# Ordering the last twenty expert tiles by block, and reading the expert outputs back block by block

## The chip, the cores and the metric

One core of one Trainium2 chip. The time is the device time of one execution in microseconds, the median of repeated runs of the same kernel. The profile is of one execution.

## What is computed

One graph layer on 3125 nodes of 256 features: layer norm, a two-layer graph convolution over 50000 edges, a linear attention, and then a mixture of experts (8 experts, two per node). Everything but the last part ends before the changed code. The last part is, cut to what matters:

```python
tokens = layernorm(x)                       # [3125, 256]
probs = softmax(tokens @ router_w.T)        # 8 experts
rw, re = top_k(probs, 2); rw = rw / rw.sum(-1)
combine = zeros((N, 8)).at[arange(N)[:, None], re].set(rw)
out = tokens
for e in range(8):
    h = gelu(tokens @ w1[e] + b1[e])
    y = h @ w2[e] + b2[e]
    out = out + combine[:, e:e + 1] * y
return x + out
```

## The kernel before

The nodes are held in C = 5 blocks of 625 (125 partitions x W = 5 rows each). For each block `router(c)` and `slot_places(c)` pick two experts per token and give each pair a place in an HBM table `expert_slots`, in which every expert has a region that fills in the order of the nodes. GpSimd scatters the token rows there (`spread_block`, ten indirect DMAs per block, L654). The experts then work on tiles of SLOT = 256 places, MOE_TILES = 32 of them. Which expert and which places tile n takes is computed on the chip (`total_read`, `table`, L1177 to L1217) and read into registers from `tab_e` and `tab_r`.

The tiles come in three stages, `STAGE_AT = (0, 7, 12, 32)`: the first 7 can be filled from three blocks, the next 5 from four, and the last 20 need all five blocks. In a stage the tiles go by expert. Before, the table of the last stage is made at t = 6 on VectorE from `totals(2)`, which TensorE computes at t = 5.

Each engine runs a loop over t = -2 to 31:

- SyncE loads tile n into one of X_BUFS = 6 buffers `xs` (L603), once tile n - 6 is used (`gate_ok` and others).
- TensorE at step t transposes tile t + 2 (L1695), projects tile t + 1 up (L1711), tile t down (L1740).
- ScalarE splits and activates (`xT_hi` L1985, `w_now` L1991, `g_sb` L2004, `h_hi` L2007).
- VectorE at step t makes `xT_lo` of tile t + 2 (L1271), `to_row` and `gate` of tile t (L1284, L1286), `h_lo` of tile t + 1 (L1290), and adds the bias and scales the output y of tile t (L1301, L1305). At t = 1 and 6 it makes tables, at t = 2 and 3 it routes block 4, and at t = 8 and 10 it adds the tokens of blocks 3 and 4 onto `acc` (`add_tokens`, L1099).
- GpSimd scatters y with two indirect DMAs per tile into `expert_out` (L665), which has one row per node and choice. Semaphores `returned[t % 6]` count them. At t = 4 it first scatters the token rows of block 4 (ten DMAs).

Behind the loop SyncE waits until all 32 tiles are returned, then reads all of `expert_out` into `back` (ten DMAs of 112 or 13 partitions, L613), and VectorE adds two halves per block onto `acc` (L1319, L1321), upon which SyncE stores the block (L617). SyncE takes its work strictly in program order, and so do the others. `Steps.did` and `Steps.wait` make an engine wait for its own earlier instructions.

Of the kernel before, what the change touches and what calls it, by code (L numbers as in the profile page):

```python
# [14 lines left out]
P = 128  # L15
# [59 lines left out]
MOST = MOE_TILES - STAGE_AT[-2]  # L75
# [32 lines left out]
def gps_layer(nc, x, src, dst, gnn_w1, gnn_b1, gnn_w2, gnn_b2, w_qkv, mem_kv, w_out, b_out, g_out,  # L108
              g_pre, router_w, moe_w1, moe_b1, moe_w2, moe_b2, out):
    ctx = ExitStack()  # L110
    with ctx:
# [156 lines left out]
        with ExitStack() as st:  # L268
# [14 lines left out]
            with ExitStack() as last:  # L283
                back = sb("back", [P, C, 2, W * DIM], F32, last)
# [4 lines left out]
            sb("before_rows", [P, HOT_BYTES + 2 * COUNTS_BYTES - 4 * EXPERTS * 2 * DIM * 4 - 3 * 2 * DIM * 4 + 352], mybir.dt.uint8, st)  # L289
            rows = sb("rows", [P, C, W, ROW], F32, st)  # L290
# [6 lines left out]
            passed = sb("passed", [P, EXPERTS], BF16, st)  # L297
# [13 lines left out]
            upto = sb("upto", [1, EXPERTS, EXPERTS], F32, st)  # L311
            tiles_f = sb("tiles_f", [1, EXPERTS], F32, st)
            tiles_i = sb("tiles_i", [1, EXPERTS], I32, st)
            tiles_n = sb("tiles_n", [1, EXPERTS], F32, st)
            tiles_new = sb("tiles_new", [1, EXPERTS], F32, st)
            tiles_sq = sb("tiles_sq", [1, EXPERTS, EXPERTS], F32, st)
            tiles_end = sb("tiles_end", [1, EXPERTS], F32, st)
            tiles_step = sb("tiles_step", [1, EXPERTS], F32, st)
            taken = sb("taken", [1, EXPERTS], F32, st)
            given = sb("given", [1, EXPERTS + 1], F32, st)  # L320
            past_e = sb("past_e", [1, MOST, EXPERTS], F32, st)
            past_n = sb("past_n", [1, MOST, EXPERTS], F32, st)
            tile_e = sb("tile_e", [1, MOST], F32, st)
            tile_n = sb("tile_n", [1, MOST], F32, st)
            tile_at_r = sb("tile_at_r", [1, MOST], F32, st)
# [97 lines left out]
        table_ok = sem("table_ok")  # L423
        spread = [sem(f"spread{s}") for s in range(STAGES)]
# [14 lines left out]
        back_in = [sem(f"back_in{c}") for c in range(C)]  # L439
        out_ready = sem("out_ready")  # L440
        acc_tok_ok = sem("acc_tok_ok")
        first_back_ok = sem("first_back_ok")
# [15 lines left out]
        back_ok = [sem(f"back_ok{k}") for k in range(SPILLED)]  # L458
# [17 lines left out]
        def total_of(s):  # L476

            return (psD if s == STAGES - 1 else psC)[0:1, 896:896 + EXPERTS]
# [44 lines left out]
        def _(sp):  # L523
# [55 lines left out]
            for i in range(BUFFERS, CH):  # L579
                k = FIRST_ORDER.index(SECOND_ORDER[i])  # L580
                sp.wait_ge(kept_ok[k], 16)
                sp.wait_ge(summed, SG * (CH + i - BUFFERS + 1))
                sp.dma_start(counts[:, i % BUFFERS].rearrange("p s j -> p (s j)"),
                             kept[k]).then_inc(back_ok[k], 16)
# [3 lines left out]
            for half in range(2):  # L588
                part = slice(EXPERTS // 2 * half, EXPERTS // 2 * half + EXPERTS // 2)
                sp.dma_start(w2_raw[:, part].rearrange("p e k f -> p (e k) f"), moe_w2[part].rearrange("e (k p) f -> p (e k) f", p=P)).then_inc(in_w2[half], 16)  # L590
            for n in range(MOE_TILES):
# [15 lines left out]
            for b in range(Y_BUFS):  # L607
                sp.wait_ge(returned[b], 32 * ((MOE_TILES - b + Y_BUFS - 1) // Y_BUFS))
            back_v = expert_out.rearrange("(j c p m) f -> p c j (m f)", j=2, p=PT, m=W)
# [4 lines left out]
            for c in range(C):  # L614
# [1428 lines left out]
```

## Time and profile before

| | us |
|---|---|
| median of 3 timed runs | 663.09 |
| lowest, highest of these | 656.7, 664.78 |
| the profiled execution's own time | 663.74 |
| its span in the trace | 661.9 |
| TensorE busy in the span | 560.7 (85%) |
| VectorE busy in the span | 495.1 (75%) |
| ScalarE busy in the span | 363.0 (55%) |
| GpSimd busy in the span | 134.5 (20%) |

Durations in the rows below are microseconds from the start of the span. PE is TensorE (PEld its weight loads), DVE is VectorE, ACT ScalarE, POOL GpSimd, SP SyncE; SPq and POOLq are the DMA issues of these two. The granted clock is given as a share of full speed, 2.4 GHz. The loop over the 32 tiles runs from about 497 to 621 us, and what follows it to 661.9 is the reading back, adding and storing.

### The profile page before, as it was taken

The numbers are of one execution on the slowest core, as the hardware profiler recorded it, in microseconds if no ns is written. First come the engines' busy times: TensorE is split into PE (matmuls) and PEld (weight loads), VectorE is DVE, ScalarE is ACT, GpSimd is POOL, SyncE is SP. The second block draws the span as 40 slices with busy tenths as digits, with TensorE's granted clock in tenths as the row PEclk, the third lists the DMA queues.
The fourth block names the chain that finished last, engine by engine and source line by source line (L and its number), as shares of the span: only waits on it lengthen the run. The fifth ranks groups of instructions, "written<-read, shape, count | busy, mean of one in ns | idle before, by whom it ended". The sixth has DMA issues, their size and how long they took to land.

```text
span 661.9 us, 13465 instructions
## 1 busy us (share of the span) xinstructions
PE 560.7 (85%) x4972; PEld 498.9 (75%) x4972; DVE 495.1 (75%) x1120; ACT 363.0 (55%) x654; POOL 134.5 (20%) x132
## 2 busy tenths in 40 slices
PE   1799995999999999998899999999759889999300
PEld 0255554999999999788799999999739779999300
DVE  5873668799999999789879814566766988888444
ACT  4034775677777777124245324446478659999200
POOL 2000000000000000000000000457573477666500
PEclk9888996999999999999899999999878979999855
DMA  6999999197688610001451673726582446453199
GB/s 165 255 284 283 284 216 336 24 334 272 206 266 325 262 41 1 18 1 62 187 218 58 255 303 164 290 60 206 159 264 67 131 124 203 143 155 118 31 252 303
DMA packets 80359, 121.16 MB, mean 183 GB/s; under 512 B 8775, under 2 KB 68972, under 8 KB 78631
## 3 DMA queue, kind: packets, MB, share of 16 engines
q1 hardware_dynamic: 70823, 107.03, 52.4%
q0 software_dynamic: 9472, 13.27, 6.4%
q8 instruction: 41, 0.67, 0.4%
q14 instruction: 23, 0.19, 0.1%
HBM read 50.00 MB, written 72.21 MB: 185 GB/s over the span
## 4 chain that ended last, share of the span: by engine, by line
PE 60%; DVE 21%; ACT 7%; DMA 5%; issue 4%; SPq 1%; POOL 0%; ACTq 0%; POOLq 0%; DVEq 0%
PE psB L1491 20%; PE psC L1379 7%; PE psB L1711 5%; DVE hot L780 4%; DMA back<-expert_out 4%; PE psA L1391 4%; PE psC L1740 4%; PE psC L1491 3%; PE psD L1391 3%; ACT counts L1785 2%; PE psD L1740 2%; PE psD L1559 2%; PE psA L1695 2%; DMA w_raw<-in_L_ffn_w_dram 1%; DVE hs L897 1%
## 5 line engine op out<-in xcount | busy, mean ns | idle before, releaser
L1491 PE MATMUL psB<-hs,counts 125*128 125x256 f16 x1600 | 215.3, 277 | 6.4 <-DVE sum_both L962 3.0
L1491 PEld LDWEIGHTS psB<-hs,counts 125*128 125x128 f16 x1600 | 174.5, 141 | 10.4 <-DVE sum_both L962 3.2
L780 DVE TENSOR_TENSOR hot<-iota_j,places 128x2048 bf16<-128x2048 bf16 x128 | 155.3, 1223 | 29.1 <-PE psA L1391 16.5
L654 POOL DMA_INDIRECT expert_slots<-rows,place x50 | 64.0, 1280 | 71.5 <-issue 54.9
L643 POOL IOTA row_of<- 128x25 f32 x1 | 0.2, 237 | 374.4 <-DVE acc L847 374.4
L1785 ACT CAST counts<-psD 128x1000 f16<-128x1000 f32 x64 | 63.5, 993 | 13.6 <-PE psD L1391 13.6
L1785 ACT CAST counts<-psA 128x1000 f16<-128x1000 f32 x64 | 63.2, 988 | 13.7 <-PE psA L1391 12.9
L1711 PE MATMUL psB<-xT_hi,w_now 128*128 128x256 f32 x256 | 50.2, 299 | 9.1 <-DVE xT_lo L1271 4.0
L1491 PE MATMUL psC<-hs,counts 125*128 125x256 f16 x400 | 53.6, 275 | 0.0
L1379 PE MATMUL psC<-wcat,xnT 128*125 128x512 f32 x100 | 51.5, 640 | 0.9 <-ACT xnT L1763 0.9
L1391 PE MATMUL psA<-hot 128*128 128x125 bf16 x512 | 49.8, 222 | 2.9 <-DVE hot L780 1.5
L1391 PE MATMUL psD<-hot 128*128 128x125 bf16 x512 | 50.0, 222 | 0.9 <-DVE hot L780 0.9
L1391 PEld LDWEIGHTS psA<-hot 128*128 128x128 bf16 x512 | 38.8, 99 | 10.9 <-DVE hot L780 5.9
L1837 ACT ACTIVATE part<-sum_both 128x256 f16<-128x256 f32 (+1 forms) x48 | 18.3, 381 | 50.9 <-DVE sum_both L962 50.9
L1711 PEld LDWEIGHTS psB<-xT_hi,w_now 128*128 128x128 f32 x256 | 38.5, 198 | 10.3 <-issue 8.7
L1391 PEld LDWEIGHTS psD<-hot 128*128 128x128 bf16 x512 | 40.0, 99 | 7.2 <-issue 3.1
L1491 PEld LDWEIGHTS psC<-hs,counts 125*128 125x128 f16 x400 | 44.2, 141 | 0.5
L665 POOL DMA_INDIRECT expert_out<-y_first,to_row x34 | 35.2, 1037 | 28.2 <-DVE y_first L1305 20.8
L1991 ACT CAST w_now<-w_split 128x1024 fp32r x32 | 33.6, 1051 | 4.0 <-issue 3.4
L665 POOL DMA_INDIRECT expert_out<-y_second,to_row x30 | 31.1, 1035 | 15.6 <-DVE y_second L1305 7.6
L1835 ACT COPY sum_both<-psB 128x256 f32<-128x256 f32 x32 | 11.9, 372 | 40.4 <-PE psB L1491 40.3
L1290 DVE TENSOR_TENSOR h_lo<-g_sb,h_hi 128x512 fp32r<-128x512 f32 x32 | 22.1, 691 | 15.9 <-ACT h_hi L2007 15.4
(322 smaller groups left out, 1012.7 us busy)
## 6 DMA issues: line engine op xcount, KB each, us to landing
expert_slots<-zeros SPq DMA_DIRECT2D x16, 1768.0 KB, 17.5
kept_counts<-counts SPq DMA_DIRECT2D x6, 4000.0 KB, 12.9
counts<-kept_counts SPq DMA_DIRECT2D x6, 4000.0 KB, 12.9
xs<-expert_slots SPq DMA_DIRECT2D x32, 272.0 KB, 2.9
back<-expert_out SPq DMA_DIRECT2D x5, 1120.0 KB
out_dram<-acc SPq DMA_DIRECT2D x5, 560.0 KB
acc<-in_x_dram SPq DMA_DIRECT2D x2, 1120.0 KB
w_raw<-in_L_ffn_w_dram SPq DMA_DIRECT2D x1, 2048.0 KB, 11.2
```

The costliest lines, as they stand in the source:

```text
L654: pool.indirect_dma_start(slots[:, :], bass.IndirectOffsetOnAxis(place[0:PT, j, n:n + 1], 0), rows[0:PT, c, d, :], None).then_inc(spread[s ...
L665: pool.indirect_dma_start(expert_out[:, :], bass.IndirectOffsetOnAxis(to_row[:, t % Y_BUFS, q:q + 1], 0), y_of(t)[:, q, :], None, bounds_c ...
L780: v.tensor_tensor(hot[:, slot].rearrange("p g w n s -> p (g w) n s"), iota_j[:, :, :].unsqueeze(1).to_broadcast([P, 2 * pairs, P, PAIR]), ...
L1290: v.tensor_tensor(h_lo[:, n % 2], g_sb[:, n % 2], h_hi[:, n % 2].bitcast(F32), ALU.subtract).then_inc(hidden_low_ok, 1)
L1379: m = pe.matmul(psC[0:PT, 512 * (n % 2):512 * (n % 2) + 512], xnT[:, n % 2, k, :], wcat[:, k, :], start=(k == 0), stop=(k == 1))
L1391: m = pe.matmul(ps[:, bank + KEYS * q:bank + KEYS * q + KEYS], hot[:, slot, pair, 0, :, s], hot[:, slot, pair, 1, 0:KEYS, s], start=True, ...
L1491: m = pe.matmul(sum_bank(g, d), counts5[0:PT, buf, a, d, :], hs2[0:PT, a, :, :].rearrange("p q f -> p (q f)"), start=first, stop=last, ski ...
L1711: m = pe.matmul(psB[:, at:at + SLOT], w1_now[:, n % 2, 1 - a, k, P * h:P * h + P], (xT_hi, xT_lo)[b][:, n % 2, k, :], start=(i == 0 and k ...
L1740: m = pe.matmul(o, (h_hi, h_lo)[a][:, t % 2, k, P * q:P * q + P], (w2_hi, w2_lo)[b][:, bass.ds(e, 1), k, :].rearrange("p a f -> p (a f)"), ...
L1785: act.copy(counts[:, k % BUFFERS, UNIT * u:UNIT * u + UNIT, :].rearrange("p (h s) j -> p h (s j)", h=2), (psA, psD)[unit % 2][:, :].rearra ...
L1837: act.activation(sum_part(0, chunk, g), sum_place(nth, g), ACT.Copy, scale=1.0 / P).then_inc(sums_high_ok, 1)
L1991: act.copy(w1_now[:, n % 2], w1_split[:, :, bass.ds(e, 1), :, :].rearrange("p s a k f -> p s (a k) f")).then_inc(w1_now_ok, 1)
```

## The change

The last stage's 20 tiles are no longer sorted by expert but by the block of their first row, and within a block by expert. With that, a bound that holds for any routing says behind how many tiles all outputs of a block are there: `BACK_AFTER = (22, 25, 25, 27, 32)`. SyncE reads block 0 back after it has issued the load of tile 28, blocks 1 and 2 behind its loop, then stores 0, reads 3, stores 1, reads 4 and stores the rest. `back` shrinks from five buffers to three and now lies where `rows` and `tokT` were. Each block is read with four DMAs (by half j and by 112 or 13 partitions) instead of two. VectorE adds block 0 at t = 28 and 29, and the others behind its loop.

For the order, `passed` (the count of tokens per expert) is kept for every block. `totals(2)` counts all 5 x 8 pairs of block and expert (RUNS = 40) at t = 4, `last_runs` on VectorE (t = 4) turns them into tile numbers, one tile per partition, `tile_rows` on TensorE (t = 6) turns the two columns into rows, and `last_table` (VectorE, t = 6) writes `tab_e` and `tab_r`. To that end the small tiles of `table` have 125 partitions instead of one (not shown; the instructions and the elements per partition are the same, and `MOST` falls from 20 to 7). The diff, cut:

```diff
+def tiles_holding(blocks):
+    given, per_block, worst = STAGE_AT[-2], 2 * PT * W, 0
+    for far in range(EXPERTS + 1):
+        behind = max(0, C - 1 - blocks)
+        more = min(per_block * behind, PT * W * behind * far)
+        for rows in range(0, min(per_block, PT * W * far) * blocks + 1):
+            ahead = min(given, (rows + more) // SLOT) if behind else rows // SLOT
+            worst = max(worst, ahead + (per_block * blocks - rows + (EXPERTS - far) * (SLOT - 1)) // SLOT)
+    return min(worst, MOE_TILES)
+BACK_BUFS = 3
+BACK_AFTER = tuple(tiles_holding(c + 1) for c in range(C))
...
@@ sync
+            def read_back(c):
+                if c == 0:
+                    sp.wait_ge(acc_tok_ok, C)
+                if c >= BACK_BUFS:
+                    sp.wait_ge(out_ready, c - BACK_BUFS + 1)
+                for b in range(Y_BUFS):
+                    sp.wait_ge(returned[b], 32 * len(range(b, BACK_AFTER[c], Y_BUFS)))
+                for j in range(2):
+                    for lo, hi in ((0, 112), (112, PT)):
+                        sp.dma_start(back[lo:hi, c % BACK_BUFS, j], back_v[lo:hi, c, j]).then_inc(last_back_in if c == C - 1 and j else back_in[c], 16)
...
+                if n == BACK_AFTER[0] + X_BUFS:
+                    read_back(0)
-            for b in range(Y_BUFS):
-                sp.wait_ge(returned[b], 32 * ((MOE_TILES - b + Y_BUFS - 1) // Y_BUFS))
-            for c in range(C):
-                for lo, hi in ((0, 112), (112, PT)):
-                    sp.dma_start(back[lo:hi, c], back_v[lo:hi, c]).then_inc(back_in[c], 16)
...
+            read_back(1)
+            read_back(2)
+            store(0)
+            read_back(3)
+            store(1)
+            read_back(4)
+            for c in range(2, C):
+                store(c)
@@ vector
-                v.tensor_tensor(passed[0:PT], passed[0:PT], members[0:PT], ALU.add).then_inc(members_ok, 1)
+                v.tensor_tensor(passed[0:PT, c + 1], passed[0:PT, c], members[0:PT], ALU.add).then_inc(members_ok, 1)
...
+            def last_runs():
+                v.wait_ge(total_used, STAGES)
+                ends = [run_end[0:PT, i] for i in range(2)]
+                st.did(v.tensor_tensor(last_n[0:PT, EXPERTS:].rearrange("p (c e) -> p c e", e=EXPERTS), last_i[0:PT].rearrange("p (c e) -> p c e", e=EXPERTS),
+                                       given[0:PT, 0:EXPERTS].unsqueeze(1).to_broadcast([PT, C, EXPERTS]), ALU.max))
+                st.did(v.tensor_copy(last_n[0:PT, 0:EXPERTS], given[0:PT, 0:EXPERTS]))
+                st.wait()
+                st.did(v.tensor_tensor(ends[0][:, 32:], last_n[0:PT, EXPERTS:], last_n[0:PT, 0:RUNS], ALU.subtract))
+                st.did(v.tensor_tensor(run_step[0:PT, 0:RUNS], last_n[0:PT, 1:RUNS + 1], last_n[0:PT, EXPERTS:RUNS + EXPERTS], ALU.subtract))
+                for i in range(6):
+                    st.wait()
+                    a, b = ends[i % 2], ends[1 - i % 2]
+                    st.did(v.tensor_tensor(b[:, 32:], a[:, 32:], a[:, 32 - (1 << i):32 + RUNS - (1 << i)], ALU.add))
+                st.wait()
+                st.did(v.tensor_scalar(run_past[0:PT], ends[0][:, 32:], ident_col[0:PT], None, ALU.is_le))
+                st.wait()
+                st.did(v.tensor_reduce(run_of[0:PT, 0:1], run_past[0:PT], AX.X, ALU.add))
+                st.did(v.tensor_tensor(run_step[0:PT], run_step[0:PT], run_past[0:PT], ALU.mult))
+                st.wait()
...
+            def last_table():
+                now = slice(STAGE_AT[-2], STAGE_AT[-1])
+                v.wait_ge(tile_row_in, 1)
+                v.tensor_scalar(tab_e[:, now], tile_row(0), EXPERTS - 1.0, None, ALU.min).then_inc(table_ok, 1)
+                v.tensor_scalar(tab_r[:, now], tile_row(1), float(EXPERTS * REGION), None, ALU.min).then_inc(table_ok, 1)
...
+            def add_back(c, j):
+                a = acc_v[0:PT, c]
+                v.wait_ge(acc_tok_ok, c + 1)
+                if c < C - 1:
+                    v.wait_ge(back_in[c], 64)
+                else:
+                    v.wait_ge((back_in[c], last_back_in)[j], 32)
+                if j:
+                    st.wait()
+                    v.tensor_tensor(a, a, back[0:PT, c % BACK_BUFS, 1], ALU.add).then_inc(out_ready, 1)
+                else:
+                    st.did(v.tensor_tensor(a, a, back[0:PT, c % BACK_BUFS, 0], ALU.add))
...
+                if t == 4:
+                    total_read(2)
+                    last_runs()
                 if t == 6:
-                    total_read(2)
-                    table(2)
+                    last_table()
+                if t in (MOE_TILES - 4, MOE_TILES - 3):
+                    add_back(0, t - MOE_TILES + 4)
...
+            for c in range(1, C):
+                for j in range(2):
+                    add_back(c, j)
@@ tensor
+                counted = passed[0:PT, 1:C + 1].rearrange("p c e -> p (c e)") if s == STAGES - 1 else passed[0:PT, STAGE_BLOCKS[s]]
+                pe.matmul(total_of(s), all_ones[0:PT, 0:PT], counted, start=True, stop=True, skip_group_check=True).then_inc(total_in, 1)
...
+            def tile_rows():
+                pe.wait_ge(tile_col_ok, 2)
+                for i in range(2):
+                    m = pe.matmul(tile_row(i), tile_col[0:LAST, i:i + 1], ident[0:LAST, 0:LAST], start=True, stop=True)
+                m.then_inc(tile_row_in, 1)
...
-                if t == 5:
+                if t == 4:
                     totals(2)
...
+                if t == 6:
+                    tile_rows()
...
                     if t == DOWN_WIDE:
-                        pe.wait_ge(total_used, STAGES)
+                        pe.wait_ge(table_ok, 2 * STAGES)
```

The part of `last_runs` left out is eleven more instructions on one or two columns in seven dependent steps (of 21 in all). Two semaphores are merged or dropped elsewhere: `back_ok` into `kept_ok`, and `first_back_ok` into the own-engine wait.

## Rows read from the trace of the kernel before

**Rows 1.** Busy us by stretch: PE, PEld, DVE, ACT, POOL, PEclk, DMA share, GB/s

```profile
545.00:612.00 67.00, 66.14 (x563) 65.93 (x562) 55.79 (x159) 63.09 (x121) 45.09 (x44) 1.00 0.53 158
634.00:652.00 18.00, 0.00 (x0) 0.00 (x0) 11.54 (x8) 0.00 (x0) 0.00 (x0) 0.50 1.03 260
652.00:657.00 5.00, 0.00 (x0) 0.00 (x0) 3.12 (x3) 0.00 (x0) 0.00 (x0) 0.50 0.99 380
```

**Rows 2.** Chain that ended last, in time order: start us, us, what

```profile
604.48 1.40 PE psB L1711 x12
...
607.75 1.41 PE psB L1711 x12
...
623.78 2.11 DMA expert_out<-y_first,to_row
...
630.23 23.91 DMA back<-expert_out
...
655.76 1.49 DVE acc L1321
```

**Rows 3.** Timeline of the tail: start us, us, engine line [idle before]

```profile
625.94 4.73 SPq L613 DMA_DIRECT2D back<-expert_out  x10
634.13 1.49 DVE L1319 TENSOR_TENSOR acc<-acc,back 125x1280 f32<-125x1280 f32 x1 [13.45 <-DMA back<-expert_out]
...
637.18 20.86 SPq L617 DMA_DIRECT2D out_dram<-acc  x10
```

**Rows 4.** DMA issues, KB, median us to landing; windows 484:487 (two), 500:540 (two)

```profile
xs<-expert_slots SPq DMA_DIRECT2D x3, 272.0 KB, 8.4
expert_slots<-rows,place POOLq DMA_INDIRECT x2, 8.6
...
xs<-expert_slots SPq DMA_DIRECT2D x6, 272.0 KB, 3.0
expert_slots<-rows,place POOLq DMA_INDIRECT x10, 3.8
```

**Rows 5.** Timeline: tile 21's second scatter, tile 29's load, tile 29's transposes

```profile
591.95 1.05 POOL L665 DMA_INDIRECT expert_out<-y_second,to_row  x1 [0.30 <-issue]
...
594.35 0.33 SPq L603 DMA_DIRECT2D xs<-expert_slots  x1
...
603.88 0.60 PE L1695 MATMUL psA<-ident,xs 128*128 128x128 f32 x4
```

**Rows 6.** Timeline: a steady VectorE step's idle time; `add_tokens` at t = 10

```profile
604.57 0.69 DVE L1290 TENSOR_TENSOR h_lo<-g_sb,h_hi 128x512 fp32r<-128x512 f32 x1 [0.59 <-ACT h_hi L2007]
...
552.69 1.53 DVE L1099 TENSOR_TENSOR acc<-acc,rows 125x1280 f32<-125x1280 f32 x1
...
554.92 0.47 PE L1711 MATMUL psB<-xT_hi,w_now 128*128 128x256 f32 x2 [0.85 <-issue]
```

**Rows 7.** Timeline at t = 3 and 4: up(5), `passed`, `h_lo` of tile 5

```profile
520.14 0.48 PE L1711 MATMUL psB<-xT_hi,w_now 128*128 128x256 f32 x2
...
521.58 0.17 DVE L1057 TENSOR_TENSOR passed<-passed,members 125x8 bf16<-125x8 bf16 x1
...
524.13 0.69 DVE L1290 TENSOR_TENSOR h_lo<-g_sb,h_hi 128x512 fp32r<-128x512 f32 x1 [0.78 <-ACT h_hi L2007]
```

**Rows 8.** `table(2)` in the timeline, then chain's up-projection, TensorE window (busy, PEclk, DMA, GB/s)

```profile
533.42 0.14 DVE L1180 TENSOR_SCALAR tiles_f<-psD 1x8 f32<-1x8 f32 x1
...
537.08 0.17 DVE L1217 TENSOR_SCALAR tab_r<-tile_at_r 1x20 int32<-1x20 f32 x1
...
537.95 2.90 PE psB L1711 x12
...
538.00:543.00 5.00, 5.00 (x24) 0.50 0.37 117
```

**Rows 9.** Timeline at the loop's end: down(31), and tile 30's first scatter

```profile
617.67 0.75 PE L1740 MATMUL psC<-w_split,h_hi 128*128 x4 [0.64 <-DVE h_lo L1290]
...
619.94 0.97 POOL L665 DMA_INDIRECT expert_out<-y_first,to_row  x1 [0.30 <-issue]
```

More of the change, by code:

```diff
@@ L74 @@
 STAGE_BLOCKS = (C - 2, C - 1, C)
-MOST = MOE_TILES - STAGE_AT[-2]
+MOST = max(STAGE_AT[s + 1] - STAGE_AT[s] for s in range(STAGES - 1))
+LAST = MOE_TILES - STAGE_AT[-2]
+RUNS = C * EXPERTS
+def tiles_holding(blocks):
[9 more added lines that the diff above has]
+BACK_AFTER = tuple(tiles_holding(c + 1) for c in range(C))
 def stage_of(n):
@@ L289, in gps_layer @@
             sb("before_rows", [P, HOT_BYTES + 2 * COUNTS_BYTES - 4 * EXPERTS * 2 * DIM * 4 - 3 * 2 * DIM * 4 + 352], mybir.dt.uint8, st)
+            with ExitStack() as last:
+                back = sb("back", [P, BACK_BUFS, 2, W * DIM], F32, last)
             rows = sb("rows", [P, C, W, ROW], F32, st)
@@ L1202, in table @@
+                st.did(v.tensor_tensor(taken[0:PT], tiles_new[0:PT], tiles_end[0:PT], ALU.subtract))
                 st.wait()
                 st.did(v.tensor_reduce(te_, pe_, AX.X, ALU.add))
[L1204 to L1205 removed]
+                st.did(v.tensor_tensor(pn_, pe_, tiles_step[0:PT, :].unsqueeze(1).to_broadcast([PT, quota, EXPERTS]), ALU.mult))
@@ L1206, in table @@
+                st.did(v.tensor_scalar(taken[0:PT], taken[0:PT], float(quota), 0.0, ALU.add, ALU.max))
                 st.wait()
-                v.tensor_scalar(tab_e[:, now], te_, EXPERTS - 1.0, None, ALU.min).then_inc(table_ok, 1)
+                v.tensor_scalar(tab_e[:, now], te_[0:1], EXPERTS - 1.0, None, ALU.min).then_inc(table_ok, 1)
                 st.did(v.tensor_reduce(tn_, pn_, AX.X, ALU.add))
-                st.did(v.tensor_tensor(taken[:], taken[:], tiles_new[:], ALU.min))
+                st.did(v.tensor_tensor(taken[0:PT], taken[0:PT], tiles_new[0:PT], ALU.min))
@@ L1210, in table @@
                 st.wait()
-                st.did(v.scalar_tensor_tensor(tn_, ident_row[0:1, 0:quota], given[:, 0:1], tn_, ALU.add, ALU.add))
+                st.did(v.scalar_tensor_tensor(tn_, ident_row[0:PT, 0:quota], given[0:PT, 0:1], tn_, ALU.add, ALU.add))
                 st.did(v.tensor_scalar(ta_, te_, float(REGION), None, ALU.mult))
@@ L1214, in table @@
                 st.did(v.scalar_tensor_tensor(ta_, tn_, float(SLOT), ta_, ALU.mult, ALU.add))
-                st.did(v.tensor_tensor(given[:, 0:EXPERTS], given[:, 0:EXPERTS], taken[:], ALU.add))
+                st.did(v.tensor_tensor(given[0:PT, 0:EXPERTS], given[0:PT, 0:EXPERTS], taken[0:PT], ALU.add))
                 st.wait()
-                v.tensor_scalar(tab_r[:, now], ta_, float(EXPERTS * REGION), None, ALU.min).then_inc(table_ok, 1)
+                v.tensor_scalar(tab_r[:, now], ta_[0:1], float(EXPERTS * REGION), None, ALU.min).then_inc(table_ok, 1)
@@ L1617, in totals @@
                     pe.wait_ge(total_used, s)
-                pe.matmul(total_of(s), all_ones[0:PT, 0:1], passed[0:PT, :], start=True, stop=True).then_inc(total_in, 1)
+                counted = passed[0:PT, 1:C + 1].rearrange("p c e -> p (c e)") if s == STAGES - 1 else passed[0:PT, STAGE_BLOCKS[s]]
[5 more added lines that the diff above has]
+                m.then_inc(tile_row_in, 1)
             Q = SLOTS
```

112 lines of the change are left out of this document (64 added, 48 removed).

## Prediction

> **What bounds the kernel now.** I read the windows first [rows 1]. From 545 to 612 us TensorE is busy 66.1 of 67.0 us at full clock: this is the steady part of the expert loop, and no other engine has to be looked at for its pace. One tile starts every 3.27 us (604.48 to 607.75 in the chain of waits [rows 2]). Behind it stands a tail in which no engine but VectorE works, and that for only part of the time, while the DMA engines are full: 260 GB/s from 634 to 652, 380 GB/s from 652 to 657 [rows 1]. The chain tells the order of that tail [rows 2]: the last scatter of expert outputs is issued by GpSimd at 623.78 and lands 2.11 us later, the ten reads of `back` go out from 625.94, the last block is there at 654.1, its second add begins at 655.76 and takes 1.49, and the last store is over at 661.9, that is 4.65 us behind the add. The timeline of the tail shows when the first block is there: 634.13, or 8.2 us behind the first read [rows 3]; the four others follow in 20.0 us, 5.0 each for 1.28 MB (125 x 2 x 1280 x 4 bytes). So the tail of 38 us is 6.4 MB read and 3.2 MB stored, with nothing beside it. The rate of 260 until 652 is the reads alone (1.28 MB in 5.0 us is 256 GB/s) although the first store went out at about 637. SyncE's transfers are thus served in the order of issue, and I use that twice below.
>
> **The tail after the change.** Blocks 0 to 3 (5.1 MB) no longer need the last tile. Block 0 is read inside the loop, 1 and 2 behind 25 tiles, 3 behind 27 tiles and once block 0's buffer is free. Only block 4, 1.28 MB, waits for all 32 tiles. What is then on the path:
>
> - last scatter lands, then read of block 4: 8.2 us by [rows 3]. It is four DMAs now instead of the first two of ten, but 1.9 us of issue (10 took 4.73) lie inside the 5.0 us that the data take.
> - second add 1.49 us. The first (j = 0) waits only for its own half and runs while the other half lands.
> - store of block 4: 4.65 us by [rows 2]. Stores 2 and 3 stand behind the read in the same queue: 1.28 MB at 380 GB/s are 3.4 us, over at about the end of the add, so they add nothing.
>
> The adds of blocks 1 to 3 (six of 1.49, 9 us) run on VectorE from the end of its loop while the last scatter and block 4 are on their way (4.5 + 8.2 us, below). Their cover is thin, some 3 us; block 3 may come only at 630 to 631 and still be added in time.
>
> Of the last scatter's landing one thing is new: a bulk read of SyncE (block 3, issued once block 0 is added at about 621, behind store 0) is in flight beside it. Unloaded it is 2.11 us [rows 2]; the scatters of rows took 3.8 us (median of ten) at moderate DMA load and 8.6 where the 1 MB read of `b2_rows` was in flight [rows 4]. I take 4.5, nearer the lower ones because block 3's data are largely through by then; ends 2.1 and 8.6.
>
> **What is added ahead of it.** Three places in the loop get more work.
>
> 1. *Totals and the new order of the last 20 tiles (t = 4).* `totals(2)` moves from t = 5 to t = 4 in TensorE's program, ahead of up(5). It waits for `members_ok` 5, VectorE's `passed`, which ends at 521.75 [rows 7]; up(5) started at 520.14. So TensorE stops for about 1.9 us. Behind up(5) wait ScalarE's gelu and VectorE's `h_lo`, which already idled 0.78 us for it; ScalarE did its `w1_now` copy until 522.5 in any case, so by my replay up(5) ends 1.9 later and `h_lo` comes 0.9 later. On VectorE `table(2)`, 20 instructions from 533.42 to 537.25 (3.83 us, 0.19 each) [rows 8], gives way to `total_read`, `last_runs` and `last_table`: 1 + 21 + 2 = 24, at 0.19 each 4.6 us, +0.8. They work on 125 partitions instead of one and on at most 40 elements, which sets no other price. The tiny matmuls `tile_rows` at t = 6 wait for VectorE's t = 4, which up(7) needs anyway: nothing. In sum +1.7, of which I expect 0.5 back: before, TensorE restarted from the table at half clock and the up-projection of a tile took 2.90 us instead of 1.40 [rows 8, 2]; the new pause (t = 5 to 6, some 3.8 us) will bring the same drop, but lies where each tile has more slack. I take +1.2; ends -1.5 (no drop this time) and +4 (a second one). SyncE's loads of tile 12 on do not wait for the table but for block 4's rows scattered at t = 4 to 8, which is unchanged.
>
> 2. *Block 0's read inside SyncE's loop (n = 28).* SyncE waits there for 22 tiles returned. Tile 21's second scatter is issued at 591.95 [rows 5], landing 2.1 to 3.8 later, so the reads go out at 594.1 to 595.8 and take 1.9 us of issue. Behind them on the queue are the loads of tiles 29, 30, 31. Tile 29's was issued at 594.35; now it comes at about 596.5 and behind 1.28 MB. TensorE wants it at 603.88 [rows 5]. The nearest row is tile 3's load behind `b2_rows` (1.05 MB): 8.4 us instead of 3.0 [rows 4]. That gives 604.9 and, with 1.28 MB instead of 1.05 and a loop at half load, 603.5 to 606.5: a stop of 0 to 3 us. I take 1.5. Tiles 30 and 31 land about 1 us apart and are wanted 3.3 us apart: no more.
>
> 3. *Adds of block 0 on VectorE (t = 28, 29).* Each is 1.49 us in a step that leaves 0.59 us idle [rows 6]. The same kind of add at t = 10 made TensorE stop 0.85 us [rows 6]. Replayed: `h_lo`(30) 1.1 late, `h_lo`(31) 2.5 late; TensorE already waited 0.64 for that [rows 9], so y(31) is 2.5 late. GpSimd, however, was behind: it issues a scatter each 1.28 us from 619.94 to 623.78 without waiting for VectorE [rows 2, 9], so its last one moves from 623.78 to only 625.35: +1.6. Ends +1 and +2.5.
>
> Adds, three buffers, wider small tiles and the merged semaphores have no other price: the `back` buffer lies on `rows` and `tokT`, last used at t = 10.
>
> **The sum.** 623.78 + 1.2 + 1.5 + 1.6 = 628.1 (last scatter issued); + 4.5 = 632.6; + 8.2 = 640.8; + 1.5 = 642.3; + 4.65 = 646.9. Against the span of 661.9 this is -15.0. The profiled execution took 663.74, the median of the three timed runs is 663.09: 648.1, say 648.
>
> The reads' price can be set against a page. From the rows a block costs 5.0 us. The Trainium skill (DMA: Bandwidth & Descriptors, Specifications) gives about 358 GB/s of HBM bandwidth for a core, by which a block would take 3.6 us and the time be 1.4 us shorter, an estimate; the trace disagrees, at 256 GB/s.
>
> **The rivals.**
>
> *Lean tail.* The last scatter meets an idle queue and lands in 2.1, the load of tile 29 is in time and the clock drop is milder: -2.4 - 1.5 - 1.2 = 643. For it: block 3's read may be done at 629. Against it: it needs three things at once.
>
> *The last scatter is held up by bulk transfers.* If it lands in 8.6 [rows 4] instead of 4.5, or the load of tile 29 comes 5 us late for the same reason, the time is 652. For it: the row with 8.6. The Trainium skill (DMA: Bandwidth & Descriptors, Queues, rings and completion order) says that the semaphore's write lands only after every earlier write of the same DMA engine, across its queues; by that rule the scatter's signal would wait for all of block 3 that is ahead of it. Only the slow rows above agree so far.
>
> *No overlap.* The change doesn't do what it says: scatters lag so that blocks 1 to 3 are still read behind the last tile. Then only block 0's 5.0 us are gained and 4.3 paid: 662. Against it: GpSimd was less than one tile behind VectorE at t = 21 [rows 5].
>
> *Slower: the clock stays low.* If TensorE, after the stop for the totals or for tile 29, ran on at the lower level (1.2 of 2.4 GHz, granted clock 0.50 [rows 8]), a tile would cost about 6.2 instead of 3.27 us, +2.9. Five such tiles more than before eat the gain of 15, ten make it 662 + 15 = 677. Against it: the drop at 537.95 [rows 8] was over two tiles later, and from 545 to 612 the granted clock is 1.00 [rows 1].
>
> **Chances.** Main forecast 0.50 (own range 645 to 651); lean tail 0.24; held up 0.18; no overlap 0.05; clock 0.03. A change of about 2% (13 us, below 649.8) is what a measurement of this kernel can tell. All of the lean case and three quarters of the main one lie beyond it: 0.62. Slower by 2% only with the clock: 0.02. Within 2%: 0.36. The range 641 to 656 takes in the ends of the unknown costs and leaves out about 2 in 10.
>
> **What the profile would show.** One tile's period of 3.27 us unchanged from t = 12 to 27; a TensorE stop of about 2 us before up(5); a stop before the transposes of tile 29 of 0 to 3 us; last scatter about 4 us later than before; blocks 0 to 3 landed before 632; VectorE waiting for block 4 alone, some 8 us behind its first read; last store about 4.65 us behind the last add. The prediction is wrong if the tail behind the last scatter is longer than 23 us, if the loop itself loses more than 6 us, or if the reads inside the loop stretch the period of a tile.

## The result and the profile after the change

| | before | after |
|---|---|---|
| median, us (4 runs each) | 661.02 | 643.51 |
| lowest, highest | 656.7, 664.78 | 640.73, 644.27 |
| profiled execution | 663.74 | 642.89 |
| its span | 661.9 | 641.1 |

By the medians the kernel is 17.5 us faster. The ratio of after to before is put at 0.971, with a 95% interval of 0.967 to 0.976, that is 16 to 22 us; the quotient of the two medians, 0.974, lies inside. The forecast was 648, with 641 to 656 as its range.

The windows of the kernel after, in the order of [rows 1]: us, then busy us of PE, PEld, DVE, ACT and POOL, the granted clock, the DMA share and GB/s.

```profile
545.00:612.00 67.00, 64.11 (x542) 63.46 (x541) 55.28 (x155) 61.65 (x119) 42.73 (x42) 1.00 0.66 189
560.00:600.00 40.00, 40.00 (x342) 39.80 (x340) 33.13 (x99) 38.43 (x75) 24.53 (x25) 1.00 0.63 175
630.00:635.00 5.00, 0.00 (x0) 0.00 (x0) 1.49 (x1) 0.00 (x0) 0.00 (x0) 0.50 0.99 332
635.00:641.00 6.00, 0.00 (x0) 0.00 (x0) 1.49 (x1) 0.00 (x0) 0.00 (x0) 0.50 0.58 206
```

The steady loop is as it was (40.00 of 40.00 us on TensorE). Of the 2.9 us that TensorE is idle in the window of 67 (0.9 before), 1.8 lie behind 600 us, in the steps where block 0 is read and added; the other 1.1 lie ahead of 560.

The chain that ended last, from tile 29's load on (start us, us, what):

```profile
594.24 6.59 DMA xs<-expert_slots
600.87 0.67 PE psA L1816 x4
...
621.31 1.67 POOL expert_out L719
622.98 0.30 POOLq L131
623.29 4.42 DMA expert_out<-y_first,to_row
627.82 0.31 SPq L636
...
629.00 6.36 DMA back<-expert_out
635.45 1.49 DVE acc L1374
```

And SyncE's queue in the timeline of the same kernel (L636 reads a block, L662 stores one):

```profile
591.56 1.62 SPq L636 DMA_DIRECT2D back<-expert_out  x4
594.24 3.01 SPq L650 DMA_DIRECT2D xs<-expert_slots  x3
...
603.05 3.94 SPq L636 DMA_DIRECT2D back<-expert_out  x8
615.64 0.77 SPq L662 DMA_DIRECT2D out_dram<-acc  x2
616.64 2.32 SPq L636 DMA_DIRECT2D back<-expert_out  x4
623.79 0.77 SPq L662 DMA_DIRECT2D out_dram<-acc  x2
627.82 1.59 SPq L636 DMA_DIRECT2D back<-expert_out  x4
629.76 7.96 SPq L662 DMA_DIRECT2D out_dram<-acc  x6
```

The last scatter is issued at 623.29, nearly where it was (623.78 in [rows 2]). Behind it one block is read instead of five, so 17.8 us follow to the end of the span instead of 38.1.

VectorE in the timeline, from the second add of block 0 on:

```profile
614.13 1.48 DVE L1374 TENSOR_TENSOR acc<-acc,back 125x1280 f32<-125x1280 f32 x1
...
616.94 0.60 DVE L1418 TENSOR_SCALAR y_first<-y_first,gate 128x256 f32<-128x256 f32 x2
618.79 0.28 DVE L1397 TENSOR_SCALAR to_row<-xs 128x2 int32 x1 [1.26 <-issue]
...
619.24 0.42 DVE L1414 TENSOR_TENSOR y_first<-psC,b_rows 128x256 f32<-128x256 f32 x1 [0.15 <-DVE gate L1399]
...
628.32 1.49 DVE L1374 TENSOR_TENSOR acc<-acc,back 125x1280 f32<-125x1280 f32 x1
632.49 1.49 DVE L1376 TENSOR_TENSOR acc<-acc,back 125x1280 f32<-125x1280 f32 x1 [2.67 <-DMA back<-expert_out]
635.45 1.49 DVE L1374 TENSOR_TENSOR acc<-acc,back 125x1280 f32<-125x1280 f32 x1 [1.47 <-DMA back<-expert_out]
```

All adds but the last two are over by 629.8. What the last two wait for is block 4 alone. (L1376 is the first add of a block, L1374 its second.)

### The profile page after: what moved, and what is told of

Its sections match the earlier page's. It is cut to its first block, busy times and chain, and to the rows that moved or that the text cites. A ratio compares the mean times of both kernels' runs of the same rounds, so it can differ in the third digit from the quotient of the medians.

```text
span 641.1 us, 13506 instructions
## 1 busy us (share of the span) xinstructions
PE 563.1 (88%) x4976; PEld 499.3 (78%) x4976; DVE 493.8 (77%) x1125; ACT 363.7 (57%) x654; POOL 135.9 (21%) x132
## 4 chain that ended last, share of the span: by engine, by line
PE 58%; DVE 22%; ACT 7%; issue 5%; DMA 5%; SPq 1%; POOL 0%; DVEq 0%; ACTq 0%; POOLq 0%
PE psB L1604 20%; PE psC L1492 7%; PE psB L1832 5%; DVE hot L834 4%; PE psA L1504 4%; PE psC L1604 3%; PE psD L1504 3%; PE psC L1863 3%; ACT counts L1908 3%; PE psD L1672 2%; PE psD L1863 1%; PE psA L1816 1%; DVE hs L951 1%; PE psA L1586 1%; ACT part L1960 1%
## 5 line engine op out<-in xcount | busy, mean ns | idle before, releaser
L708 POOL DMA_INDIRECT expert_slots<-rows,place x50 | 64.0, 1280 | 70.7 <-issue 55.5
L1492 PE MATMUL psC<-wcat,xnT 128*125 128x512 f32 x100 | 50.2, 626 | 0.9 <-ACT xnT L1886 0.9
L719 POOL DMA_INDIRECT expert_out<-y_second,to_row x30 | 32.7, 1091 | 17.0 <-DVE y_second L1418 10.2
## 6 DMA issues: line engine op xcount, KB each, us to landing
expert_slots<-zeros SPq DMA_DIRECT2D x16, 1768.0 KB, 17.5
```

Source lines behind the costliest of these rows:

```text
L708: pool.indirect_dma_start(slots[:, :], bass.IndirectOffsetOnAxis(place[0:PT, j, n:n + 1], 0), rows[0:PT, c, d, :], None).then_inc(spread[s ...
L719: pool.indirect_dma_start(expert_out[:, :], bass.IndirectOffsetOnAxis(to_row[:, t % Y_BUFS, q:q + 1], 0), y_of(t)[:, q, :], None, bounds_c ...
L1492: m = pe.matmul(psC[0:PT, 512 * (n % 2):512 * (n % 2) + 512], xnT[:, n % 2, k, :], wcat[:, k, :], start=(k == 0), stop=(k == 1))
```

## The balance of the two profiled executions

"y(n)" is the start of VectorE's first bias add of tile n (psC into y; L1301 before, L1414 after).

| stretch | before | after | difference |
|---|---|---|---|
| start to y(3) | 519.96 | 515.37 | -4.6 |
| y(3) to y(26) | 85.22 | 85.79 | +0.6 |
| y(26) to last scatter | 18.60 | 22.13 | +3.5 |
| last scatter to the end of the span | 38.1 | 17.8 | -20.3 |

The first line is not the change. All variants below have the same work up to y(3) as the kernel after, and their profiled executions reach it at 515.4, 514.2, 519.7, 515.9, 514.3, 512.5, 519.1, 514.4, 520.6 and 519.6 (experiments 1 to 10). The early part of one kernel differs by this much between executions: in the first 100 us the granted clock was 0.91 in the profile before and 0.98 in the one after. So the spans of two profiles can lie 8 us apart for that alone. Experiment 1 shows that this is no gain of the change: its profile reaches y(3) at 515.4 too, and its median is that of the kernel before. In the stretches behind y(3) the two profiles differ by +4.1 - 20.3 = -16.2 us; the medians say -17.5, and the interval of the ratio, 16 to 22 us, just holds the 16.2.

## Experiments

Each kernel is a variant of the one after; its diff is against that one. Experiments 1 to 4 ran on one chip (before 660.12, 13 runs), 5 to 8 on another (660.84, 11 runs), 9 and 10 on a third (661.35, 11 runs).

**1. The new order alone.** All blocks are read and added behind the last tile.

```diff
-BACK_AFTER = tuple(tiles_holding(c + 1) for c in range(C))
+BACK_AFTER = (MOE_TILES,) * C
...
-                if n == BACK_AFTER[0] + X_BUFS:
-                    read_back(0)
...
+            read_back(0)
             read_back(1)
@@ vector
-                if t in (MOE_TILES - 4, MOE_TILES - 3):
-                    add_back(0, t - MOE_TILES + 4)
...
-            for c in range(1, C):
+            for c in range(C):
```

> The new order of the last 20 tiles and all that makes it, but every block is read back only behind all 32 tiles and added behind the loop (three buffers, stores in between as in the change). Theory (the gain is the overlap, the order itself costs about 0.6 us): 661 us, no difference to before beyond 2 us; behind the last scatter 36 to 38 us as before. Rival (part of the gain comes from ahead of the tail, since the two profiled runs differ by 4 us already at tile 4): 657 us.

660.08 us, ratio 1.000 (0.996 to 1.004). The new order is no gain by itself: the last scatter is issued at 619.11, the first read at 621.32, and the tail is 37.8 us, nearly as long as before (38.1). It costs next to nothing in this execution either; y(3) to y(26) is 85.09 (before 85.22). All of the gain is the overlap that the order permits.

**2. Block 0 behind SyncE's loop.** Its read stands right ahead of `read_back(1)`, its adds behind VectorE's loop.

```diff
-                if n == BACK_AFTER[0] + X_BUFS:
-                    read_back(0)
...
+            read_back(0)
             read_back(1)
@@ vector
-                if t in (MOE_TILES - 4, MOE_TILES - 3):
-                    add_back(0, t - MOE_TILES + 4)
...
-            for c in range(1, C):
+            for c in range(C):
```

> As the change, but block 0 is read and added behind the loops, not in them. Theory (in-loop read 1.05 us, in-loop adds 2.45 us, both on the path; the later reads of block 3 fit under the last scatter): the last scatter is issued 3.5 us earlier and the time is 641 us. Rival (the tail gives it back, because block 3 now waits for block 0's add until after the loop and block 4 for both): 643.5 to 646 us.

644.17 us, ratio 0.978 (0.973 to 0.982). The rival held. GpSimd and SyncE in the timeline:

```profile
616.92 1.71 POOL L718 DMA_INDIRECT expert_out<-y_first,to_row  x1 [0.31 <-issue]
618.94 1.32 POOL L718 DMA_INDIRECT expert_out<-y_first,to_row  x1 [0.30 <-issue]
620.56 1.10 POOL L718 DMA_INDIRECT expert_out<-y_first,to_row  x1 [0.30 <-issue]
...
620.45 2.33 SPq L636 DMA_DIRECT2D back<-expert_out  x4
...
626.65 1.59 SPq L636 DMA_DIRECT2D back<-expert_out  x4
```

The loop is relieved as expected: y(27) to y(31) is 10.78 us (before 10.68, after 13.47), and no load is late. The last scatter comes 2.3 us sooner behind y(26), where 3.5 were expected. But store 0 is issued 1.1 us and block 3's read 0.1 us ahead of the last scatter, and the read of block 4, which waits for that scatter's signal, goes out 6.1 us behind it instead of 4.5. And from here on GpSimd's scatters take 1.71 and 1.32 us instead of 0.97 while VectorE adds. Two new questions, then: what delays the signal, and what stretches the scatter.

**3. Block 0 read in the loop, added behind it.** Only the change to VectorE of experiment 2.

```diff
-                if t in (MOE_TILES - 4, MOE_TILES - 3):
-                    add_back(0, t - MOE_TILES + 4)
-            for c in range(1, C):
+            for c in range(C):
```

> As the change with block 0's read inside SyncE's loop, but its two adds behind VectorE's loop. Theory: TensorE still stops about 1 us before the transposes of tile 29; the last scatter comes 2.4 us earlier; 641.5 us. Rival (the adds cost nothing net, since GpSimd and not VectorE sets the last scatter): 643.5 us, last scatter not earlier by more than 1 us.

645.13 us, ratio 0.976 (0.971 to 0.981), longer than either expectation. y(27) to y(31) is 10.76: the 2.8 us that this stretch gained in length belong to the two adds. Yet the last scatter comes only 1.3 us sooner behind y(27) (16.22 us instead of 17.52, before 15.06): it follows y(31) by 5.46 us instead of 4.05, since VectorE's adds now begin beside the last scatters. The stop for tile 29's load stays (its transposes start 4.09 us behind tile 28's, steady 3.28). Behind the last scatter it goes as in 2: read 3 is issued at 627.12, the last scatter at 627.24, read 4 only at 633.67, 6.4 us later.

**4. Totals one step later.** `totals(2)`, `total_read` and `last_runs` at t = 5, the rest at t = 7.

```diff
@@ vector
-                if t == 4:
+                if t == 5:
                     total_read(2)
                     last_runs()
-                if t == 6:
+                if t == 7:
                     last_table()
@@ tensor
-                if t == 4:
+                if t == 5:
                     totals(2)
...
-                if t == 6:
+                if t == 7:
                     tile_rows()
```

> As the change, but the totals are taken at t = 5 on TensorE, the order is worked out at t = 5 on VectorE, and the rows and the table are made at t = 7. Theory (the stop for the totals costs 0.6 us at y(4) and is made up later): 643.2 us, y(3) to y(4) 4.8 instead of 5.4 us, no difference that can be measured. Rival (TensorE's whole stop of 1.6 us is lost): 641.9 us.

645.35 us, ratio 0.979 (0.975 to 0.983), 2.2 and 3.5 us above the two expectations. y(3) to y(4) is 5.21 us, where 4.8 was expected and the change has 5.39; y(3) to y(26) is 85.85, after the change 85.79. The two profiled executions have the same span, 641.1 us. So nothing is won by the later step; why the median lies above the change's, the profile doesn't show.

**5. Read 3 held until the last scatter is in.** Experiment 2 with one more line.

```diff
-BACK_AFTER = tuple(tiles_holding(c + 1) for c in range(C))
+BACK_AFTER = tuple(tiles_holding(c + 1) for c in range(C - 2)) + (MOE_TILES, MOE_TILES)
```

> As e2 (block 0 read and added behind the loops), but block 3's read also waits for all 32 tiles, so that no bulk read is in flight while the last scatter lands. Theory (a bulk transfer in flight holds back the last scatter's signal: 2.1 and 2.2 us with none, 4.4 with a store, 6.1 and 6.4 with a read): from the last scatter's issue to the first read that waits for it 3 us at most (store 0 may be in flight), then 8 + 5 us for two blocks, 1.5 for the add, 4.2 for the store: 644 to 645 us, the same as e2. Rival (the signal is late because GpSimd's own instructions take longer beside VectorE's adds): 6 us as in e2, and 648 us.

645.15 us, ratio 0.978 (0.974 to 0.982). GpSimd and SyncE in the timeline:

```profile
620.76 1.10 POOL L718 DMA_INDIRECT expert_out<-y_first,to_row  x1 [0.30 <-issue]
...
619.64 0.77 SPq L660 DMA_DIRECT2D out_dram<-acc  x2
623.84 1.59 SPq L636 DMA_DIRECT2D back<-expert_out  x4
```

The signal is there 3.08 us behind the issue instead of 6.1, with only store 0 on its way, which is issued 1.1 us ahead in both. The scatters are still stretched to 1.71 and 1.32. So the bulk read delays the signal, and something else stretches the instruction. Store 1, which goes out 2.3 us behind the last scatter in experiment 2 and only behind the signal here, may have a share in the 3.0 us between them. The total does not gain, since block 3 then stands in the tail.

**6. Half of block 0 in the loop.** Only `j = 0` is read behind tile 28's load, `j = 1` behind the loop.

```diff
                 if n == BACK_AFTER[0] + X_BUFS:
-                    read_back(0)
+                    read_back(0, (0,))
...
+            read_back(0, (1,))
             read_back(1)
```

> As the change, but only one half (0.64 MB) of block 0 is read inside SyncE's loop, the other half behind the load of tile 31. Theory (tile 29's load waits in the queue behind the whole 1.28 MB): it lands in about 4.5 us instead of 6.6, TensorE does not stop before tile 29's transposes (3.28 us from tile 28's), and the time is 0.8 us shorter at most, no difference that can be measured. Rival (the load is late because SyncE issues it late, behind the wait for 22 tiles): a stop of 0.5 to 1 us as before.

643.53 us, ratio 0.976 (0.972 to 0.980). Tile 29's transposes are in time, 3.28 us behind tile 28's (594.60, 597.88); after the change it is 4.29 (596.58, 600.87). Its load had to queue behind 0.64 MB instead of 1.28: the three loads of that window land 4.0 us behind their issue (median), after the change 6.6. It also goes out 0.7 us sooner before tile 28's transposes, which alone would not have been enough for the 1.0 us of the stop. This shows the stop and its cause; the microsecond is too small to be seen in the ratios.

**7. A fourth buffer.** Blocks 0 to 3 each have a buffer (block 3's in three pieces of free SBUF), are read behind the loop as soon as their tiles are returned, and store 0 goes out before read 4. Only block 4 waits for a buffer.

```diff
+            read_back(0)
             read_back(1)
             read_back(2)
-            store(0)
             read_back(3)
-            store(1)
+            store(0)
             read_back(4)
-            for c in range(2, C):
+            for c in range(1, C):
                 store(c)
```

> A version meant to beat the change: block 0 read and added behind the loops, a fourth buffer made of space that is free by then, so that blocks 0 to 3 are all read behind 25 to 27 tiles and none waits for an add; then store 0, block 4, stores 1 to 4. Theory (loops 3.5 us shorter; the last scatter meets at most store 0, so its signal comes in 2.2 to 4.4 us; then 7.6 + 1.5 + 4.2): last scatter to end 17 us, 640 us, ratio to the change about 0.994. Rival (the 2.56 MB of stores behind block 4's read become the bound: 6.7 us behind the read instead of 4.2 behind the add): 641.5 us.

643.63 us, ratio 0.974 (0.970 to 0.978), where 640 or, by the rival, 641.5 was expected. The last scatter is issued at 625.50, its signal takes 4.8 us. Four blocks read in a row, and store 0 at 624.37, keep the DMA engines full until then, as the windows (columns as above) show; behind the last add the stores are the bound.

```profile
624.00:626.00 2.00, 0.00 (x0) 0.00 (x0) 1.87 (x3) 0.00 (x0) 1.70 (x2) 0.64 1.05 234
```

The timeline of the same kernel:

```profile
630.26 1.58 SPq L646 DMA_DIRECT2D back<-expert_out  x4
632.19 9.26 SPq L670 DMA_DIRECT2D out_dram<-acc  x8
...
637.29 1.49 DVE L1387 TENSOR_TENSOR acc<-acc,back 125x1280 f32<-125x1280 f32 x1 [0.56 <-DMA back<-expert_out]
```

The last store is over 7.1 us behind this add, since four stores (2.56 MB) are still to be moved; after the change it is 4.2 us, with three. What four buffers win at the reads, this takes back.

**8. Late adds held until all scatters are in.** Experiment 2, with VectorE waiting for the last tile before it adds. It is a control, not an improvement.

```diff
+            for b in range(Y_BUFS):
+                v.wait_ge(returned[b], 32 * len(range(b, MOE_TILES, Y_BUFS)))
             for c in range(C):
```

> As e2, but VectorE begins its adds only when all 32 tiles are returned. Theory (an add with two inputs in SBUF, 1.49 us, stretches a scatter instruction of GpSimd that runs beside it from 0.97 to 1.3 to 1.7 us): the last four scatters take 0.97 us each, the last is issued 1.4 us sooner behind y(31) (4.4 us behind it instead of 5.45), and its signal comes in 2.2 us; the adds of four blocks (12 us) then stand behind it, so the time is 648 us. Rival (the scatters are long for another reason, such as bulk DMA): 1.3 to 1.7 us each.

649.1 us, ratio 0.983 (0.978 to 0.988). GpSimd and VectorE in the timeline:

```profile
618.34 0.98 POOL L718 DMA_INDIRECT expert_out<-y_first,to_row  x1 [0.30 <-issue]
619.62 0.98 POOL L718 DMA_INDIRECT expert_out<-y_first,to_row  x1 [0.30 <-issue]
...
621.79 1.49 DVE L1375 TENSOR_TENSOR acc<-acc,back 125x1280 f32<-125x1280 f32 x1 [5.27 <-DMA expert_out<-y_first,to_row]
```

Without adds beside them the scatters take 0.98 us each, and the last one follows y(31) by 4.38 us, exactly as before; with the adds it is 5.45 in experiments 2 and 5. So it is the adds that stretch the scatters, and the two ahead of the last put it off by 1.1 us. And with nothing issued shortly ahead of it, the last scatter's signal is there after 2.2 us.

**9. A quiet end of the loop.** The change as it is, but read 3 waits for all 32 tiles and both early stores go behind it. It separates the adds in the loop from the transfers of that time.

```diff
-BACK_AFTER = tuple(tiles_holding(c + 1) for c in range(C))
+BACK_AFTER = tuple(tiles_holding(c + 1) for c in range(C - 2)) + (MOE_TILES, MOE_TILES)
...
-            store(0)
             read_back(3)
+            store(0)
             store(1)
```

> As the change, but store 0 and block 3's read wait until all 32 tiles are returned, so nothing bulky is in flight between the end of block 2's read and the last scatter. It asks what made VectorE stand still 1.26 us ahead of tile 31's to_row in the change, in e4 and in e6, with no releaser in the trace. If it is bulk DMA in flight (store 0 goes out 3.1 us before it ends each time): idle 0.2 us as in e2 and e5, and the last scatter 1.1 us earlier behind y(26). If it comes with the two adds inside the loop: 1.1 to 1.3 us as before. Last scatter's signal in 2.1 to 2.5 us in either case; the time is longer by about 4 us, since two blocks are read behind it.

654.15 us in one run. VectorE and GpSimd in the timeline:

```profile
623.52 0.17 DVE L1397 TENSOR_SCALAR to_row<-xs 128x2 int32 x1 [0.27 <-issue]
...
627.79 1.32 POOL L719 DMA_INDIRECT expert_out<-y_first,to_row  x1 [0.30 <-issue]
```

The standstill of 1.26 us ahead of the last `to_row` is gone, and y(27) to y(31) is 12.51 us instead of 13.47. The last scatter's signal takes 2.6 us, and the last scatter comes 1.6 us sooner behind y(26) (1.1 expected). The tail behind it is 24.5 us instead of 17.8, the price of block 3 and two stores moved back into it. Of the 11.2 us by which this span is longer than that of the change, 5.3 lie ahead of y(3); the 4 us that were expected can't be judged by one run.

**10. Read 4 ahead of store 1.** Experiment 6 with the two exchanged. It was meant to beat the change.

```diff
             read_back(3)
-            store(1)
             read_back(4)
-            for c in range(2, C):
+            for c in range(1, C):
                 store(c)
```

> A version meant to beat the change: e6 (half of block 0's read in the loop, the other half behind it) with store 1 issued behind block 4's reads instead of ahead. Theory (store 1 alone made the last scatter's signal late, 4.4 to 4.7 us): signal in 2.1 to 2.8 us, block 4 there 1.9 us earlier; stores 1 to 3, 1.92 MB, 5 us, then end 1 to 2 us behind where store 4 alone would have: 1 us shorter than the change, 642.5 us, perhaps not to be measured. Rival (another thing than store 1 holds the signal): 4.4 us and 644.5 us.

645.07 us, ratio 0.976 (0.971 to 0.980), not the 642.5 of the theory. The signal comes sooner (scatter issued at 625.13, read 4 at 628.53: 3.4 us, against 4.7 in experiment 6). The last add begins at 635.75, and the span ends 5.7 us behind its end, instead of 4.2 after the change: three stores instead of two stand behind read 4 and ahead of block 4's. What is won at the signal is lost at the stores.

None of the variants beats the change, and 6, 7 and 10 can't be told from it.

**What the last scatter's signal depends on.** From the issue of the last scatter to SyncE's next read (in 8: to VectorE's first late add):

| in flight from SyncE | us |
|---|---|
| nothing issued lately (before, 1, 8, 9) | 2.2, 2.2, 2.2, 2.6 |
| store 0, issued 1.1 us ahead (5) | 3.1 |
| read 3, issued 4 to 6 us ahead (10) | 3.4 |
| read 3, issued 5 to 7 us ahead, and store 1, issued 0.5 us behind (after, 4, 6) | 4.5, 4.5, 4.7 |
| the rest of four reads, and store 0, issued 1.1 us ahead (7) | 4.8 |
| store 0, issued 1.1 us ahead, read 3 of 1.28 MB, 0.1 us ahead, and store 1, 2.3 us behind (2, 3) | 6.1, 6.4 |

This is the rule that the prediction cited: the Trainium skill (DMA: Bandwidth & Descriptors, Queues, rings and completion order) has a signal land only behind the earlier writes of the same DMA engine, whatever queue they are from. The table agrees in that bulk issued ahead of the scatter makes the signal later. But store 1, issued 0.5 us behind the scatter, makes it later too, by 1.3 us (6 against 10), and the table can't tell the rule from plain sharing of the engines.

## Why the prediction was right in its total and off in some of its terms

*What bounds the kernel, and the tail.* Held. Experiment 1 shows that the serial reading back was the cost, and that reordering alone gives nothing. Of the terms, the signal was put at 4.5 and took 4.5; block 4's read at 8.2 ([rows 3]) and took 7.6 (627.82 to 635.40); the store at 4.65 and took 4.2. Together the tail is 17.8 us against 18.85. The adds of blocks 1 to 3 lay beside it, with 2.67 us to spare (VectorE's idle time ahead of block 4's first add; their cover was put at some 3). The value for the signal was right, the reason only in part: besides block 3's read, issued at 616.64, store 1 stood next to the scatter (623.79), which the forecast didn't see. Experiments 6 and 10 put its share at 1.3 us. "Stores 2 and 3 add nothing" held for this kernel, and experiments 7 and 10 show how near the edge it is: one more store behind the last read costs 1.5 us (experiment 10). That SyncE's transfers are served in the order of issue, as the prediction read from the old tail, does not hold strictly: from 630 to 635 us the kernel after moves 1.66 MB (332 GB/s), more than block 4's 1.28 MB, while that block is there only at 635.4, so part of stores 2 and 3 goes beside the read.

*Totals at t = 4.* TensorE waits for `passed`, as said, but 1.57 us instead of 1.9, and `h_lo` of tile 5 idles 1.39 us instead of the 0.78 of [rows 7] (timeline after):

```profile
517.21 0.23 PE L1732 MATMUL psD<-passed,all_ones 125*125 125x40 bf16 x1 [1.57 <-DVE passed L1111]
...
520.15 0.69 DVE L1403 TENSOR_TENSOR h_lo<-g_sb,h_hi 128x512 fp32r<-128x512 f32 x1 [1.39 <-ACT h_hi L2130]
```

The instructions of `last_runs` take 4.2 us (521.95 to 526.12; 4.6 were put down with `last_table`). The clock drop moved too. It comes sooner and is milder: from 526 to 531 the granted clock averages 0.66, where the kernel before has 1.00, and behind 531 it is back at 1.00, where the kernel before has 0.50 from 538 to 543.

The term was +1.2, and y(3) to y(26) gives +0.6. That number holds clock as well as change. In the kernels with the new order the stretch is the longer the lower the mean granted clock of the 25 us behind y(3), though not exactly (1 and the kernel after differ by 0.7 at the same clock):

| kernel (experiment) | mean granted clock, 25 us behind y(3) | y(3) to y(26), us |
|---|---|---|
| 10 | 1.00 | 84.8 |
| 1 | 0.93 | 85.1 |
| after | 0.93 | 85.8 |
| 4 | 0.87 | 85.9 |
| 2, 3, 5 to 9 | 0.80 to 0.81 | 86.6 to 86.8 |
| before | 0.86 | 85.2 |

At the clock of the kernel before only experiment 4 can be set beside it, which gives +0.6 too. The prediction's ends, -1.5 with no drop and +4 with a second one, compare with -0.4 (experiment 10, no drop) and +1.4 to +1.5 (the seven at 0.80 to 0.81, whose clock falls more than once). What decides in which execution the clock falls is not shown.

*Tile 29's load.* Held in mechanism: issued at 594.24, landed 6.6 us later (8.4 was the row it was taken from), TensorE stops.

```profile
600.87 0.66 PE L1816 MATMUL psA<-ident,xs 128*128 128x128 f32 x4 [0.86 <-DMA xs<-expert_slots]
```

The price is 1.0 us instead of 1.5, and experiment 6 takes it away.

*Adds of block 0 in the loop.* This is the term that was mis-sized: +1.6, and between y(27) and the last scatter there are 17.52 us against 15.06, +2.45. Three parts make it up. y(31) comes 2.8 us later behind y(27), where 2.5 was put down. GpSimd then makes up 1.0 of it, as the prediction said (0.9): before, it was behind and began tile 31's scatters 3.10 us behind y(31); after, it stood waiting for VectorE and began them 2.07 behind. The third part is the step that failed, "Adds, three buffers, wider small tiles and the merged semaphores have no other price". The first add of block 1 (620.65) runs beside tile 31's first scatter, which takes 1.67 us instead of 0.97, and the last scatter stands behind it: +0.7.

```profile
610.84 1.66 POOL L719 DMA_INDIRECT expert_out<-y_second,to_row  x1 [0.96 <-DVE y_second L1418]
...
618.11 0.97 POOL L719 DMA_INDIRECT expert_out<-y_first,to_row  x1 [0.37 <-issue]
619.39 0.97 POOL L719 DMA_INDIRECT expert_out<-y_first,to_row  x1 [0.30 <-issue]
621.31 1.67 POOL L719 DMA_INDIRECT expert_out<-y_first,to_row  x1 [0.95 <-DVE y_first L1418]
```

The adds inside the loop stretch a scatter each as well (610.84 and 614.79), but that costs nothing: GpSimd has caught up when it waits for VectorE at 621.31. Experiment 8 shows the cause, with 0.98 us for every scatter once the adds wait.

Of the 2.8 us at y(31) some 1.0 is the standstill ahead of `to_row`, which is gone in experiment 9. The replay of the waits had come out near 2.5 without it, so its agreement at y(31) is partly luck.

*The sum.* In the loop 0.6 + 1.0 + 2.45 = 4.1, forecast 4.3; in the tail -20.3, forecast -19.3. That the loop's sum comes out so near is luck: the totals and tile 29 cost less than forecast, the adds more. That the profiled execution ended 5.8 us below the forecast span is for 4.6 us the early part, which is not the change. The median ended 4.5 below 648: 2.1 of it is that the kernel before, with a fourth run, has 661.02 instead of 663.09, and 1.2 is in the terms above; the rest isn't accounted for. The lean tail (643) is not what happened, although the time is near it: none of its three conditions, an undisturbed scatter, a punctual load of tile 29, no cost at the totals, was met in full. The held-up scatter did appear, but in experiments 2 and 3, at 6.1 and 6.4. The clock stayed full from 560 to 600, and blocks 1 and 2 were read from 603.05 on, so neither the slow clock nor the missing overlap came.

## What to carry to other kernels

Where a tail is one long serial transfer that depends on the last item, reorder the work so that most of it depends on earlier items; the order itself gains nothing, the overlap does, and its bound is what still hangs on the last item plus the stores that pile up behind it. Look at what is issued within a few microseconds of the small transfer that everybody waits for: with a bulk read at that moment, and a store soon behind it, its signal took 6.1 us here, without them 3.1 (experiments 2 and 5). When spare steps of VectorE are filled with long two-input adds, price the scatters that GpSimd issues beside them too.

## What was not expected of the hardware

**VectorE's adds lengthen GpSimd's indirect DMAs.** An indirect DMA instruction takes 0.97 us alone and 1.67 to 1.71 when an add of 125 x 1280 f32 with both inputs in SBUF (1.49 us) runs beside it; in experiment 8, the control, it stays at 0.98. The kernel before has it on a smaller scale. A scatter that begins beside `h_lo`, which also reads two inputs from SBUF, takes 1.34 us; one beside a bias add, whose input psC is in PSUM, takes 0.97 (timeline before):

```profile
611.77 0.42 DVE L1301 TENSOR_TENSOR y_second<-psC,b_rows 128x256 f32<-128x256 f32 x1
611.88 0.97 POOL L665 DMA_INDIRECT expert_out<-y_second,to_row  x1 [0.30 <-issue]
...
616.83 0.69 DVE L1290 TENSOR_TENSOR h_lo<-g_sb,h_hi 128x512 fp32r<-128x512 f32 x1
617.02 1.34 POOL L665 DMA_INDIRECT expert_out<-y_second,to_row  x1 [0.95 <-DVE to_row L1284]
```

The Trainium skill (SBUF — State Buffer, Who interferes with whom) says that a VectorE instruction with two SBUF inputs contends with a GpSimd instruction that reads SBUF. The trace agrees, if the instruction's reading of `to_row` counts as such a read; that it does is argued, not shown.

**A standstill of VectorE with no releaser.** Ahead of the last `to_row` VectorE stands still for 1.26 us in the kernel after and in experiment 4, 1.14 in 6 and 1.08 in 10, and the profile names no instruction or DMA that ends it. Everywhere else it is 0.23 to 0.27. The chain of the kernel after tells where it lies: at L1394, where VectorE's queue loads tile 31's expert number from `tab_e` into a register.

```profile
617.27 0.26 DVEq L1394
617.54 0.85 issue
618.39 0.19 DVEq L1394
```

The four that have it share two things, adds of block 0 inside the loop and store 0 with read 3 issued in the 3 us or so before. Experiment 9 has the adds without these transfers and doesn't show it. Experiment 2 has bulk reads in flight at that time (264 GB/s from 612 to 616), but neither the adds nor a store, and doesn't show it either. What makes the register load slow, and whether the store or the read sets it off, stays open.

**Reads and stores together are faster than reads.** The window 630 to 635 moves 332 GB/s, with block 4's read and stores 2 and 3 in it; reads alone went at 256. So the stores that stand behind the read cost less than their size would at the rate of reads.
